# Transformer blocks on one core: the order of feed-forward and value products in the attention turns, and the place of the second norm's statistics

### Which function is being tuned?

```python
xn = _layernorm(x)                      # mean and variance over the last 128
x = x + _L0_attn_ref(xn, ...) + _L0_ffn_ref(xn, ...)
    # attention: 16 heads of 64, causal, softmax with a ghost term in the denominator
    # ffn: silu(gate) * up, 128 -> 352 -> 128, x, h and weights rounded to FP4 in blocks of 16
xn = _layernorm(x)
x = x + _L1_attn_ref(xn, ...) + _L1_ffn_ref(xn, ...)
    # eight layers of attention linear in the sequence, each with a feed-forward part of 512
    # router over 8 experts: logits = xn @ router_w + router_b, the best 2, softmax; experts of 512
```

### What was edited?

In the attention turns, the value products of a step are issued ahead of the turn of x (step 2), of the gate and up products (step 3) and of the down product (step 5). The turn of h (step 4) is still ahead of them. The second norm's statistics of batches 0, 1 and 2 are taken in turns 26, 28 and 30, on VectorE and GpSimd; those of batch 3 stay in the routing stage. In the routing stage, VectorE normalises two of the four tiles of a chunk, and GpSimd makes x_hi from the copy in SBUF instead of ScalarE from PSUM.

```diff
+def statistics_of_batch(dve, k, b):
+    for t in range(b * TB, (b + 1) * TB):
+        dve.bn_stats(k.stats[:, t % TB, :], k.resid[:, t, :]).then_inc(k.stat.sem, 1)
+    dve.wait_ge(k.stat.sem, (b + 1) * TB)
+    for t in range(b * TB, (b + 1) * TB):
+        ins = dve.bn_aggr(k.mv[:, t, :], k.stats[:, t % TB, :])
+    ins.then_inc(k.aggregated.sem, 1)
+
+def invert_root_of_batch(pool, k, b):
+    at = slice(b * TB, (b + 1) * TB)
+    pool.wait_ge(k.aggregated.sem, b + 1)
+    chain = Chain(pool, k.shift_links)
+    chain.n = 3 * b
+    chain.link(pool.tensor_scalar(k.var[:], k.mv[:, at, 1], EPS_OUTER, None, ALU.add))
+    chain.link(pool.tensor_tensor(k.rstd[:, at], k.var[:], k.power[:], ALU.pow))
+    chain.link(pool.tensor_tensor(k.shift[:, at], k.mv[:, at, 0], k.rstd[:, at], ALU.mult))
+    pool.tensor_scalar(k.shift[:, at], k.shift[:, at], -1.0, None, ALU.mult).then_inc(k.shifted.sem, 1)
...
+def final(t):
+    return lives(t) and t >= TURNS - 6 and t % 2 == 0
...
                     if step == 4 and then:
                         turn_neg(n, 0)
+                    if step == 4 and now:
+                        ffn_turn_h(t)
+                    if now:
+                        values(t, 2 * step - 2)
+                        values(t, 2 * step - 1)
                     if step == 2 and then:
                         ffn_turn_x(n)
                     if step == 3 and then:
                         ffn_up(n)
-                    if step == 4 and now:
-                        ffn_turn_h(t)
                     if step == 5 and now:
                         ffn_down(t)
-                    if now:
-                        values(t, 2 * step - 2)
-                        values(t, 2 * step - 1)
...
                     if step == 5 and lives(t + 2):
                         ffn_scale_x(t + 2)
+                    if step == 4 and final(t):
+                        slots.wait_done(dve, "out", t - 1, 1)
+                        statistics_of_batch(dve, k, t % 8 // 2 - 1)
...
+                    if u == 11 and final(t):
+                        invert_root_of_batch(pool, k, t % 8 // 2 - 1)
...
-            def low_half(c):
-                pool.wait_ge(kept.sem, 2 * c + 2)
+            def halves(c):
+                pool.wait_ge(kept.sem, c + 1)
+                pool.tensor_copy(k.x_hi[:, chunk(c)], k.state[:, chunk(c)]).then_inc(made.sem, 1)
+                pool.wait_ge(made.sem, MADE + 8 + c)
                 pool.tensor_tensor(k.x_lo[:, chunk(c)], k.state[:, chunk(c)], k.x_hi[:, chunk(c)].bitcast(F32),
                                    ALU.subtract)
...
                 act.activation(k.state[:, chunk(c)], bank[XT + c % 2][:], ACT.Copy).then_inc(kept.sem, 1)
-                act.activation(k.x_hi[:, chunk(c)], bank[XT + c % 2][:], ACT.Copy).then_inc(kept.sem, 1)
...
-            for b in range(BATCH):
-                statistics(b)
+            normalise(0)
+            normalise(1)
+            statistics_of_batch(dve, k, BATCH - 1)
+            normalise(2)
             for c in range(CHUNKS):
+                if c + 3 < CHUNKS:
+                    normalise(c + 3)
                 best_two(c)
```

More of the change, by code:

```diff
@@ L158, in first_norm @@
         stats = sbuf(ctx, nc, "n1_stats", [P, TILES, 6])
-        power = sbuf(ctx, nc, "n1_power", [P, TB])
         var = sbuf(ctx, nc, "n1_var", [P, TB])
@@ L200, in invert_root @@
                 chain.link(pool.tensor_scalar(var[:], k.mv[:, at, 1], EPS_OUTER, None, ALU.add))
-                chain.link(pool.tensor_tensor(k.rstd[:, at], var[:], power[:], ALU.pow))
+                chain.link(pool.tensor_tensor(k.rstd[:, at], var[:], k.power[:], ALU.pow))
                 chain.link(pool.tensor_tensor(raw.shift[:, at], k.mv[:, at, 0], k.rstd[:, at], ALU.mult))
@@ L205, in _ @@
             make_constants(pool, k)
-            pool.memset(power[:], -0.5).then_inc(k.made.sem, 1)
+            pool.memset(k.power[:], -0.5).then_inc(k.made.sem, 1)
             pool.wait_ge(k.made.sem, CONSTANTS + 1)
@@ L1093, in second_norm_and_routing @@
         loaded, made = count("loaded"), count("made")
-        stat, aggregated, shift_links, shifted = (count(n) for n in (
-            "stat", "aggregated", "shift_links", "shifted"))
-        normed, turned, kept = count("normed"), count("turned"), count("state_kept")
+        normed, turned, kept = [count(f"normed{i}") for i in range(2)], count("turned"), count("state_kept")
         logit, log_out, log_turned, log_kept = (count(n) for n in (
@@ L1100, in second_norm_and_routing @@
             "best_found", "best_indexed", "links", "second_exped", "ranked"))
-        MADE = 3 + EXPERTS + UNITS_MOE
+        MADE = 2 + EXPERTS + UNITS_MOE
         def hold(eng, cnt, n):
@@ L1120, in _ @@
         def _(pool):
[L1121 to L1130, removed]
-            def low_half(c):
-                pool.wait_ge(kept.sem, 2 * c + 2)
+            def halves(c):
+                pool.wait_ge(kept.sem, c + 1)
+                pool.tensor_copy(k.x_hi[:, chunk(c)], k.state[:, chunk(c)]).then_inc(made.sem, 1)
+                pool.wait_ge(made.sem, MADE + 8 + c)
                 pool.tensor_tensor(k.x_lo[:, chunk(c)], k.state[:, chunk(c)], k.x_hi[:, chunk(c)].bitcast(F32),
                                    ALU.subtract)
-            pool.memset(power[:], -0.5).then_inc(made.sem, 1)
-            pool.wait_ge(made.sem, 1)
-            invert_root(0)
             pool.memset(earlier[:], 1.0).then_inc(made.sem, 1)
@@ L1145, in _ @@
                 pool.memset(unit_at[:, u:u + 1], float(u)).then_inc(made.sem, 1)
-            invert_root(1)
+            invert_root_of_batch(pool, k, BATCH - 1)
             pool.wait_ge(made.sem, MADE)
@@ L1159, in _ @@
             for c in range(CHUNKS):
-                low_half(c)
-                if c in (0, 2):
-                    invert_root(c // 2 + 2)
+                halves(c)
         @block.tensor
@@ L1166, in turn_x @@
             def turn_x(c):
-                pe.wait_ge(normed.sem, c + 1)
-                hold(pe, kept, 2 * (c - 1))
+                for by in normed:
+                    pe.wait_ge(by.sem, c + 1)
+                hold(pe, kept, c - 1)
                 for t in range(TC):
@@ L1186, in _ @@
                     turn_x(c + 1)
-                pe.wait_ge(kept.sem, 2 * c + 1)
+                pe.wait_ge(kept.sem, c + 1)
                 hold(pe, log_out, c - 1)
@@ L1208, in normalise @@
             def normalise(c):
-                act.wait_ge(shifted.sem, c // 2 + 1)
-                for t in range(TC):
+                act.wait_ge(k.shifted.sem, c // 2 + 1)
+                for t in range(2):
                     n = c * TC + t
                     ins = act.activation(k.rows[:, n, X0:X0 + D], k.resid[:, n, :], ACT.Identity,
-                                         bias=shift[:, n:n + 1], scale=k.rstd[:, n:n + 1])
-                ins.then_inc(normed.sem, 1)
+                                         bias=k.shift[:, n:n + 1], scale=k.rstd[:, n:n + 1])
+                ins.then_inc(normed[0].sem, 1)
             def keep(c):
@@ L1242, in _, with normalise @@
         def _(dve):
[L1243 to L1249, removed]
+            def normalise(c):
+                dve.wait_ge(k.shifted.sem, c // 2 + 1)
+                for t in range(2, TC):
+                    n = c * TC + t
+                    ins = dve.tensor_scalar(k.rows[:, n, X0:X0 + D], k.resid[:, n, :], k.rstd[:, n:n + 1],
+                                            k.shift[:, n:n + 1], ALU.mult, ALU.add)
+                ins.then_inc(normed[1].sem, 1)
             def best_two(c):
@@ L2186, in program @@
         k.rstd = sbuf(ctx, nc, "rstd", [P, TILES])
+        k.shift = sbuf(ctx, nc, "second_shift", [P, TILES])
+        k.stats = sbuf(ctx, nc, "second_stats", [P, TB, 6])
+        k.var = sbuf(ctx, nc, "second_var", [P, TB])
+        k.power = sbuf(ctx, nc, "power", [P, TB])
+        k.stat, k.aggregated, k.shift_links, k.shifted = (Count(ctx, nc, f"r_{n}") for n in (
+            "stat", "aggregated", "shift_links", "shifted"))
         k.x_hi = sbuf(ctx, nc, "x_hi", [P, BATCH * SEQ], F32R)
```

### What does the profiler show before the change?

One profiled execution on the slowest core, in us unless ns is written; L12 is line 12 of the kernel. 1 busy time (PEld: TensorE's weight loads), 2 busy tenths in 40 slices (PEclk: granted clock), 3 DMA queues, 4 the chain that ended last, 5 costly groups with the idle time before them and its releaser, 6 DMA issues. The chain is left out here.

```text
span 2356.5 us, 42501 instructions
## 1 busy us (share of the span) xinstructions
PE 2167.2 (92%) x13914; PEld 1434.9 (61%) x13914; DVE 1794.7 (76%) x4355; ACT 1493.5 (63%) x2635; POOL 1591.0 (68%) x1756
## 2 busy tenths in 40 slices
PE   3999999999999999999999659999999999996994
PEld 2666666666666666666666336666666666664883
DVE  6777777777777777777776458888888888884995
ACT  4545454555455545555554638888888888896883
POOL 5666666666667666766676627887888788883563
PEclk9999999999999999999999869999999999998997
DMA  5000000000000000000000010000000000000554
GB/s 180 25 3 4 2 4 2 3 3 4 2 3 3 4 3 2 4 3 3 2 1 1 28 30 11 17 11 20 16 11 15 20 11 15 7 7 27 163 166 142
DMA packets 59060, 57.50 MB, mean 24 GB/s; under 512 B 9953, under 2 KB 44193, under 8 KB 58721
## 3 DMA queue, kind: packets, MB, share of 16 engines
q1 hardware_dynamic: 52800, 42.54, 6.0%
q0 software_dynamic: 4992, 10.30, 1.3%
q10 hardware_dynamic: 1056, 2.10, 0.3%
HBM read 36.31 MB, written 18.60 MB: 23 GB/s over the span
## 5 line engine op out<-in xcount | busy, mean ns | idle before, releaser
L728 ACT ACTIVATE probT<-score_t 128x512 f32<-128x512 f32 (+3 forms) x768 | 335.2, 489 | 560.3 <-PE score_t L578 556.1
L993 POOL TENSOR_TENSOR prob_sum<-prob_sum,probT 128x1024 f32<-128x1024 f32 (+3 forms) x256 | 415.9, 1625 | 50.0 <-ACT probT L728 26.7
L824 DVE TENSOR_REDUCE neg_part<-work 128x2 f32<-128x1024 f32 (+3 forms) x256 | 250.4, 1021 | 131.7 <-PE work L558 131.7
L590 PE MATMUL av<-probT,v_sb 128*64 128x512 f32 (+3 forms) x1536 | 288.4, 496 | 0.0
L1616 PE MATMUL l_bank<-l_h,l_w 128*128 128x512 f32 x512 | 230.4, 593 | 1.0 <-ACT l_x L1720 1.0
L1748 DVE TENSOR_SCALAR l_xhat<-l_bank,l_mv,l_rstd 128x128 f32<-128x128 f32 x512 | 173.1, 401 | 47.0 <-POOL l_rstd L1508 40.7
L1665 ACT ACTIVATE l_h<-l_bank,l_col 128x512 f32<-128x512 f32 x256 | 175.4, 687 | 23.4 <-PE l_bank L1583 22.3
L985 POOL TENSOR_SCALAR_AFFINE_SELECT probT<-probT 128x256 f32<-128x256 f32 x256 | 119.5, 467 | 96.3 <-ACT probT L728 96.2
L590 PEld LDWEIGHTS av<-probT,v_sb 128*64 128x64 f32 x1536 | 96.0, 136 | 141.0 <-issue 108.6
L1000 POOL TENSOR_TENSOR prob_sum<-probT 128x768 f32<-128x768 f32 x64 | 136.1, 2127 | 53.9 <-ACT probT L728 53.9
L824 DVE TENSOR_REDUCE neg_max<-work 128x2 f32<-128x256 f32 (+3 forms) x128 | 103.3, 826 | 84.7 <-PE work L558 84.7
(11 more groups left out here) (301 smaller groups left out, 6104.2 us busy)
## 6 DMA issues: line engine op xcount, KB each, us to landing
e_w_raw<-in_e_w SPq DMA_DIRECT2D x46, 256.0 KB
sorted_rows<-sink SPq DMA_DIRECT2D x1, 6072.0 KB, 19.2
e_rows<-sorted_rows SPq DMA_DIRECT2D x23, 264.0 KB, 3.3
l_w<-in_l_w SPq DMA_DIRECT2D x16, 256.0 KB, 2.9
resid<-in_x SPq DMA_DIRECT2D x4, 512.0 KB, 7.7
ffn_x_raw<-in_x SPq DMA_DIRECT2D x32, 64.0 KB, 1.8
out<-resid SPq DMA_DIRECT2D x8, 256.0 KB, 2.3
w_raw<-in_wqkv SPq DMA_DIRECT2D x1, 1536.0 KB, 8.4
```

The source lines that it names most:

```text
L590: ins = pe.matmul(av[half(h), c0:CH], v_sb[:, t // 2 % 2, j, t % 2 * P + h * DH:t % 2 * P + h * DH + DH], probT[:, n % RING, h, c0:CH], st ...
L728: act.activation(probT[:, n % RING, h, c0:CH], st[:, (2 * n + h) % 3, c0:CH], ACT.Exp, scale=SCALE)\
L824: slots.release(dve.tensor_reduce(to.rearrange("p h a -> p (h a)"), work[:, slots.at("rows", n, r), :, 0:width], AX.X, ALU.max, negate=Tru ...
L993: pool.tensor_tensor(to, to, slot, ALU.add).then_inc(summed.sem, 1)
```

### What were the times without the change?

| | us |
|---|---|
| median of 3 runs (2359.91 to 2363.95) | 2361.34 |
| profiled execution | 2358.35 |
| its span | 2356.5 |
| TensorE busy | 2167.2 (92%) |
| VectorE busy | 1794.7 (76%) |
| GpSimd busy | 1591.0 (68%) |
| ScalarE busy | 1493.5 (63%) |

### Faster or slower?

Change in run time: -1.0%.

The changed kernel takes 2337.38 us (median of 4 runs, 2334.65 to 2340.03) against 2361.49 us, a ratio of 0.9895 (95% interval 0.988 to 0.9911): 24 us less. The profiled execution took 2336.92 us with a span of 2335.1 us, 21.4 us under that of before.

A forecast was written before the change was run, and what follows sets the result against it. The prediction took TensorE to bound attention and ScalarE the second norm and routing. Its terms, 3.4 - 0.5 + 7, made about 10 us less, giving 2351.5 us, range 2345 to 2358 us.

The forecast's parts named there:

- the gate and up products: Attention, step 3: they show no wait, so moving them behind the value products brings nothing.
- the down product: Attention, step 5: its wait of 3.4 us in all (15 waits) goes once it stands behind the value products.
- the turn of h: Attention, step 4: the transposition of h is not moved and keeps its wait of 8.1 us (30 waits).
- The moved turn of x: Attention, step 2: the transposition of x shows no wait, so moving it brings nothing.
- The routing: Second norm and routing: 11.1 us leave ScalarE, the limit there; 7 us of TensorE's 12.8 us of waits come back.
- The statistics in the turns: Attention turns 26, 28 and 30: statistics of three batches moved there cost at most 1 us.
- The way to end slower: Attention: value products wait for GpSimd's clearing in 32 turns, adding 15 us, some 2369 us; slower by over 0.2%: chance 0.06.

### Why was the prediction wrong in size?

The direction was right (faster, forecast 2351.5 us); the time, 2337.4 us, lies under the range of 2345 to 2358 us.

**Main cause of the 24 us.** TensorE sets the time of attention, and the new order changes less often between the three ways in which it uses its array: 64 rows (scores), 64 columns (denominators, values), and the whole (feed-forward, V projection, output). In an odd turn, the stretch from the denominators to the next scores has three changes, not five, and takes 5.48 us, not 5.84 us; in an even one three, not four, 4.11 us (709.52 to 713.63 us) and not 4.26 us (716.10 to 720.36 us). That is 0.15 to 0.18 us for each change, some 11 us in all of attention. The second part is the down product's wait for VectorE's row maxima, some 6 us, and the third the routing stage, 7.6 us in the profiles (whose spans differ by 21.4 us, with the layers and experts behind 1.9 us longer). With the gate and up products alone moved, which waited for nothing, the kernel took 2350.47 us against 2359.43 us; with the down product alone moved 2350.94 us. With both put between the two value products, so that their waits stay hidden but the changes come back, it took 2352.18 us: 0.9966 of before, not 0.9895. The Trainium skill, "TensorEngine Tiling (Array Packing)", section Key Properties, says: "Changing tiling mode (not just tile) drains the TensorE". The traces agree in that each change costs time; that page of the Trainium skill gives no price, here it is the 0.15 to 0.18 us, and no run here shows the drain itself.

What the traces do show is where the next weights are loaded. Within one shape a load runs beside the matmul ahead of it; at a change it starts only with its own matmul. The first weight load of the V projection, in the kernel before behind the value products, of another shape (its matmul starts at 756.13 us too), and in the kernel after behind the gate and up products, of the same shape (their last matmul runs from 748.59 us to 749.05 us):

```profile
756.13 0.19 PEld L615 LDWEIGHTS work<-w_hi,x_hi 128*128 128x128 f32 x1 [0.81 <-issue]
748.59 0.19 PEld L641 LDWEIGHTS work<-w_hi,x_hi 128*128 128x128 f32 x1
```

The load takes 0.13 to 0.19 us, near the price of a change. That the one is the reason of the other is not tested.

**Where the step failed.** The prediction read what attention could give from the list of waits: the gate and up products "show no wait, so moving them brings nothing", the down product its 3.4 us. It counted about 3 us; attention gave 15.8 us, and the gate and up products moved alone brought 9.0 us. The loss at a change of shape, put at nothing there, is no wait for another engine. The profile counts it mostly as busy time of the matmuls: TensorE's busy total fell from 2167.2 us to 2155.7 us with the same 13914 matmuls. Step by step: the gate and up products give 0.15 us in 16 even turns and 0.36 us in 15 odd ones, 7.8 us; the down product gives 0.30 us in 16 even turns, all of it wait, and 0.29 us in 16 odd ones, 0.09 us of it wait, 9.4 us. Its wait was thus mis-sized too: 6.2 us, of which the list has 3.4 us. The steps sum to 17.2 us; the lengths of turns give 15.8 us (1.02 us a pair), and the rest is not traced.

**What held.** The wait of the down product went, and the turn of h kept its 8.1 us. The moved turn of x brought nothing, but for another reason than that it had no wait. In even turns its move takes one change of shape away, and step 2 takes 6.75 us before and 6.76 us after, because the output product behind it waits for VectorE in both: it starts 0.15 us after VectorE's instruction ends. In odd turns the number of changes stays as it was. The routing was put at 7 us and gave 7.6 us in the profiles, 4.1 us of it ahead of the first transposition (7.05 us against 2.98 us) and 3.5 us in the chunks and behind them. With TensorE's order put back, routing and statistics together gave 6.4 us (2.1 to 8.7 us), with 2.4 us lost to the statistics. The parts of the routing change were not run one by one.

**The statistics in the turns** were put at no more than 1 us and cost nothing: the turns that hold them take 37.46 us and 40.3 us like the others. This hangs on the new order: with the old one each of them made the down product wait 1.03 us, and the even turns that hold them grew by 0.8 us.

**The way to end slower** was that the value products, now earlier, would wait for GpSimd's clearing of later keys. They don't: their 1,536 matmuls show no idle time before them, as before.

**Open.** Why a change of shape costs what it does is not shown, and its price is not one number: 0.15 us in an even turn, 0.18 us in step 3 and 0.19 us in step 5 of an odd one.

### What carries over to other kernels?

Where TensorE is the limit and its work mixes matmuls on half the rows, half the columns and the whole array, try putting those of one shape next to each other; read the cost from start to start of the same sequence in two orders, since neither the list of waits nor the idle column of the matmuls names it here. A stretch with no waits is not a stretch with nothing to gain, and a change taken away gives nothing where the next matmul waits for another engine anyway. And work added to another engine is cheap where the bound engine has other work ahead of the result: 2.3 us of statistics on VectorE cost 0.8 us a turn in one order and nothing in the other.

### What was not expected of the hardware?

- A change between 64*128, 128*64 and 128*128 use of the array costs TensorE 0.15 to 0.19 us each time in attention (granted clock 1.00), with no wait of a matmul marked.
- One tile of 128x128 normalised on VectorE took 654 ns on average in the routing stage, more than the 480 ns on ScalarE; with the tiles shared out two and two, the copy of x_hi moved and three batches' statistics gone, the stage still became 7.6 us faster.
